# A gated cross-attention and FP4 feed-forward block: probabilities split to f16 and transposed by transfers, scale parts on the Pool engine

## What was changed

The normalised f32 probabilities in `se` are converted to f16 by ScalarE (`prob_hi`), and VectorE subtracts that from the f32 value for the low part (`prob_low`), for eight heads at a time. SyncE transposes both parts by one transfer per eight heads (`probs_t`). `attend` does three f16 matmuls per head (high x high, high x low, low x high); the values are split once per batch. `se` has one buffer where it had two. The f32 transposes of TensorE and the copies of ScalarE are gone. The block scales are split by the Pool engine (`scale_parts`), the two products with the scale parts are one operation, and the two halves of a quantised operand are transposed by one transfer. The order of stages is new on every engine.

```diff
-        se = sb("se", [P, 2, 2048])
+        se = sb("se", [P, 2048])
-        pT = sb("pT", [P, H, P])
+        ph = sb("ph", [P, 2, 2, H // 2, P], F16)
+        pT = sb("pT", [P, 2, 2, H // 2, P], F16)
...
@@ quantise (VectorE)
             def parts():
-                if row is not None:
-                    done(nc.vector.tensor_reduce(row[:, 0:1], scale, AX.X, ALU.max))
...
-                done(nc.vector.tensor_scalar(sf, scale, fac[0], fac[1], ALU.mult, ALU.mult))
-                after()
-                done(nc.vector.tensor_scalar(c9, sf, SPLIT9, None, ALU.mult))
-                after()
-                done(nc.vector.tensor_tensor(d9, c9, sf, ALU.subtract))
-                after()
-                done(nc.vector.tensor_tensor(sp[:, 0, :], c9, d9, ALU.subtract))
-                after()
-                done(nc.vector.tensor_tensor(sp[:, 1, :], sf, sp[:, 0, :], ALU.subtract))
+                done(nc.vector.tensor_reduce(row[:, 0:1], scale, AX.X, ALU.max))
...
             def products():
                 after()
-                done(nc.vector.tensor_tensor(lo3, hi3, over(sp[:, 1, :]), ALU.mult))
-                after()
-                done(nc.vector.tensor_tensor(hi3, hi3, over(sp[:, 0, :]), ALU.mult))
+                ve.wait_ge(parted, T.at(PARTS, PARTS))
+                done(nc.vector.tensor_tensor(both, grid3.unsqueeze(1).to_broadcast([P, 2, BLOCK, nb]),
+                                             sp[:, :, :].unsqueeze(2).to_broadcast([P, 2, BLOCK, nb]), ALU.mult))
@@ SyncE
-                        for s, y in enumerate((hh, hl)):
-                            sp.dma_start_transpose(hT[:, s::2, :], y[:, :]).then_inc(ht_in[s], 16)
+                        sp.dma_start_transpose(hT[:, :, :], hhl[:, :, :].rearrange("p s n -> p (s n)"))\
+                            .then_inc(ht_in, 16)
+                def probs_t(u):
+                    N = T + 2
+                    if steps_of(N):
+                        sp.wait_ge(pl_ok, N.at(2, u + 1))
+                        hold()
+                        if (N + -1).begun():
+                            sp.wait_ge(pv_pe, (N + -1).at(1, 1))
+                            hold()
...
+                        sp.dma_start_transpose(pT[:, u, :, :, :].rearrange("p s h r -> p (s h) r"),
+                                               ph[:, u, :, :, :].rearrange("p s h r -> p (s h r)"))\
+                            .then_inc(pt_in[u], 16)
...
-                    side(); loads(); store(); keys(); queries(); hidden_t(); quantised_t()
+                    loads(); side(); store(); keys(); queries(); hidden_t(); probs_t(0); probs_t(1)
+                    quantised_t()
@@ Pool
+            def scale_parts(T, ready, parted, sc, sp, fac):
+                scale, sf, c9, d9 = (sc[:, i, :] for i in (1, 3, 4, 5))
+                po.wait_ge(*ready)
+                pool.tensor_scalar(sf, scale, fac[0], fac[1], ALU.mult, ALU.mult).then_inc(parted, 1)
+                po.wait_ge(parted, T.at(PARTS, 1))
+                pool.tensor_scalar(c9, sf, SPLIT9, None, ALU.mult).then_inc(parted, 1)
+                po.wait_ge(parted, T.at(PARTS, 2))
+                pool.tensor_tensor(d9, c9, sf, ALU.subtract).then_inc(parted, 1)
+                po.wait_ge(parted, T.at(PARTS, 3))
+                pool.tensor_tensor(sp[:, 0, :], c9, d9, ALU.subtract).then_inc(parted, 1)
+                po.wait_ge(parted, T.at(PARTS, 4))
+                pool.tensor_tensor(sp[:, 1, :], sf, sp[:, 0, :], ALU.subtract).then_inc(parted, 1)
...
-                    softmax(0); queries_low(); mask_term(); softmax(1); norm2(); norm1(); softmax(2)
-                    softmax(3); keys_values_low()
+                    softmax(0); softmax(1); softmax(2); mask_term(); queries_low(); hidden_parts(); norm1()
+                    norm2(); softmax(3); row_parts(); keys_values_low()
@@ ScalarE
-                    exps(0); prob_out(0); prob_out(1); exps(1); prob_out(2); prob_out(3); hidden_magnitude()
-                    queries(); attention_hi(); weights(0); silu(0); silu(1); silu(2); silu(3); exps(2)
-                    weights(1); weights(2); exps(3); weights(3); row_magnitude(); rows_hi(); silu(4); silu(5)
-                    context_hi(); keys()
+                    exps(0); weights(0); exps(1); weights(1); exps(2); exps(3); attention_hi(); queries()
+                    silu(0); hidden_magnitude(); silu(1); prob_hi(0); silu(2); silu(3); values_hi(); rows_hi()
+                    silu(4); prob_hi(1); context_hi(); weights(2); row_magnitude(); weights(3); silu(5); keys()
@@ VectorE
+                def prob_low(u):
+                    if not steps_of(N):
+                        return
+                    ve.wait_ge(ph_ok, N.at(2, u + 1))
+                    vec.tensor_tensor(ph[:, u, 1, :, 0:SK],
+                                      se[:, 8 * u * SK:8 * (u + 1) * SK].rearrange("p (h k) -> p h k", k=SK),
+                                      ph[:, u, 0, :, 0:SK], ALU.subtract).then_inc(pl_ok, 1)
...
-                    hidden_scales(); output(); h_values(); inverse(0); h_parts(); h_rounding(); inverse(1)
-                    attention_low(); h_to_grid(); mult(0); rows_in(); mult(1); middle(); middle_norm()
-                    weights(0); h_products(); mult(2); weights(1); rows_normal(); normal2(); weights(2)
-                    row_scales(); mult(3); x_values(); maxima(0); maxima(1); x_parts(); x_rounding()
-                    rows_low(); x_to_grid(); mult(4); x_products(); values_f32(); context_low(); maxima(2)
-                    inverse(2); mult(5); maxima(3); weights(3); inverse(3)
+                    inverse(0); inverse(1); output(); hidden_scales(); inverse(2); attention_low(); h_values()
+                    h_row(); weights(0); rows_in(); weights(1); mult(0); middle(); h_rounding(); mult(1)
+                    h_to_grid(); rows_normal(); h_products(); middle_norm(); mult(2); prob_low(0); values_f32()
+                    normal2(); inverse(3); row_scales(); mult(3); x_values(); mult(4); maxima(0); values_low()
+                    x_rounding(); context_low(); prob_low(1); weights(2); x_to_grid(); maxima(1); weights(3)
+                    rows_low(); mult(5); x_products(); maxima(2); maxima(3)
@@ TensorE
-                    for i in range(4):
-                        j = 4 * u + i
-                        last = mm(ps_a[32 * i:32 * i + 32, u * P:(u + 1) * P], v32[0:SK, DH * j:DH * j + DH],
-                                  pT[0:SK, j, :], start=True, stop=True)
+                    for k, (v, p) in enumerate(((vhi, 0), (vhi, 1), (vlo, 0))):
+                        for i in range(4):
+                            j = 4 * u + i
+                            last = mm(ps_a[32 * i:32 * i + 32, u * P:(u + 1) * P], v[0:SK, DH * j:DH * j + DH],
+                                      pT[0:SK, u // 2, p, j % 8, :], start=k == 0, stop=k == 2)
...
-                    prob(0); prob(1); query_projection(); weights(0); prob(2); prob(3); f1(0); attend(0)
-                    weights(1); attend(1); attend(2); attend(3); f1(1); output_projection(); weights(2); f1(2)
-                    f1(3); f1(4); scores(0); scores(1); rows_t(); keys_values(); weights(3); f1(5); context_t()
-                    scores(2); scores(3); down(0, 0, 4); down(1, 4, 8); down(2, 8, IT)
+                    query_projection(); attend(0); attend(1); attend(2); weights(0); weights(1); attend(3)
+                    f1(0); output_projection(); f1(1); f1(2); keys_values(); context_t(); rows_t(); f1(3)
+                    f1(4); scores(0); f1(5); weights(2); scores(1); down(0, 0, 4); scores(2); down(1, 4, 8)
+                    scores(3); weights(3); down(2, 8, IT)
```

More of the change, by code:

```diff
@@ L165, in program @@
         xv, xa = sb("xv", [P, D]), xn2
-        xh, xl = sb("xh", [P, D], F16), sb("xl", [P, D], F16)
+        xhl = sb("xhl", [P, 2, D], F16)
+        xh, xl = xhl[:, 0, :], xhl[:, 1, :]
         xsc = sb("xsc", [P, 6, XB])
@@ L172, in program @@
         ha = sb("ha", [P, I])
-        hh, hl = sb("hh", [P, I], F16), sb("hl", [P, I], F16)
+        hhl = sb("hhl", [P, 2, I], F16)
+        hh, hl = hhl[:, 0, :], hhl[:, 1, :]
         hsc = sb("hsc", [P, 6, HB])
@@ L194, in program @@
         GB, DB = GT * XB, KT * HB
-        flat_p = pT[:, :, :].rearrange("p h r -> p (h r)")
+        flat_p = pT[:, :, :, :, :].rearrange("p u s h r -> p (u s h r)").bitcast(F32)
         g_scale, g_inv0 = flat_p[:, 0:GB], flat_p[:, GB:2 * GB]
@@ L260, in program @@
         rd_ok, pg_ok, pr_ok = sem("rd_ok"), sem("pg_ok"), sem("pr_ok")
-        pt_pe, pt_out = sem("pt_pe"), sem("pt_out")
+        pad_ok = sem("pad_ok")
+        ph_ok, pl_ok = sem("ph_ok"), sem("pl_ok")
+        pt_in = [sem(f"pt_in{i}") for i in range(2)]
         pv_pe, at_hi, at_lo = sem("pv_pe"), sem("at_hi"), sem("at_lo")
@@ L264, in program @@
         ln2, rs2 = sem("ln2"), sem("rs2")
-        xq_step, xq_abs = sem("xq_step"), sem("xq_abs")
-        xqt_in = [sem(f"xqt_in{i}") for i in range(2)]
```

(126 more changed lines are left out.)

81 lines of the change are left out of this document (42 added, 39 removed).

## The program it belongs to

```
x: (16, 512, 512) f32    ctx: (16, 120, 512)    group_prob: (16, 512, 120)    mask: (16, 512, 120)
q, k, v = layernorm(x) @ wq + bq, ctx @ wk + bk, ctx @ wv + bv        # 16 heads of 32
p   = softmax(q k^T / sqrt(32) + (1 - mask) * -1e9) * group_prob      # per head, 512 x 120
x   = x + tanh(g_xattn) * ((p @ v) @ wo + bo)
xq  = fp4(layernorm(x))         # blocks of 16: scale = max|x| / 6, values on the grid 0 .. 6
h   = silu(xq @ fp4(w_gate)^T) * (xq @ fp4(w_up)^T)                   # 1408 wide
out = x + tanh(g_ffn) * (fp4(h) @ fp4(w_down)^T)
```

## Where the time went without the edit

| what | value |
|---|---|
| median of 3 runs | 2309.19 us (2307.94 to 2311.71) |
| profiled execution: time / span | 2313.13 us / 2311.3 us |
| granted clock of TensorE, mean | 0.978 of full speed |
| PE busy | 2115.5 us (92%) |
| DVE busy | 2092.0 us (91%) |
| ACT busy | 1434.5 us (62%) |
| POOL busy | 1008.3 us (44%) |
| q1, transfers: share of 16 DMA engines | 32.7% |
| chain that ended last | PE 83%, DVE 9%, SP's queue 4% |

### Its profile

One profiled execution on the slowest core, in us unless ns is written; L12 is line 12 of the kernel. 1 busy time (PEld: TensorE's weight loads), 2 busy tenths in 40 slices (PEclk: granted clock), 3 DMA queues, 4 the chain that ended last, 5 costly groups with the idle time before them and its releaser, 6 DMA issues.

```text
span 2311.3 us, 48006 instructions
## 1 busy us (share of the span) xinstructions
PE 2115.5 (92%) x16200; PEld 1253.9 (54%) x16200; DVE 2092.0 (91%) x5482; ACT 1434.5 (62%) x3666; POOL 1008.3 (44%) x864
## 2 busy tenths in 40 slices
PE   0346999999999999999999999999999999999996
PEld 0234555565555655555555655555555555565542
DVE  6997999999999999999999999999999999898994
ACT  2455766666666766666666766666666766575630
POOL 2223444444545444444545444444545444444420
PEclk9967999999999999999999999999999999999998
DMA  7011233333332333333333333333433333333221
GB/s 250 10 23 27 60 71 64 72 64 72 67 71 61 75 70 66 72 63 72 67 71 63 74 70 67 71 63 71 69 68 64 71 70 65 62 71 67 57 47 39
DMA packets 438789, 155.88 MB, mean 67 GB/s; under 512 B 414608, under 2 KB 414608, under 8 KB 438544
## 3 DMA queue, kind: packets, MB, share of 16 engines
q1 hardware_dynamic: 438544, 152.82, 32.7%
HBM read 41.95 MB, written 16.78 MB: 25 GB/s over the span
## 4 chain that ended last, share of the span: by engine, by line
PE 83%; DVE 9%; SPq 4%; issue 2%; DMA 2%; ACT 1%; POOL 0%; DVEq 0%; ACTq 0%
PE ps_f L1203 12%; PE ps_f L1205 12%; PE ps_f L1204 12%; PE ps_d L1203 9%; PE ps_d L1205 8%; PE ps_d L1204 8%; PE ps_a L1299 3%; PE ps_p L1204 2%; PE ps_p L1205 2%; PE ps_p L1203 2%; PE ps_s L1277 2%; PE ps_t L1277 2%; PE ps_s L1317 2%; PE ps_t L1374 1%; PE ps_a L1203 1%
## 5 line engine op out<-in xcount | busy, mean ns | idle before, releaser
L1203 PE MATMUL ps_f<-WGU,xqT 128*128 128x512 f16 (+1 forms) x1536 | 556.3, 362 | 3.6 <-DVE h L1023 3.6
L1205 PE MATMUL ps_f<-WGU,xqT 128*128 128x512 f16 (+1 forms) x1536 | 555.6, 362 | 0.0
L1204 PE MATMUL ps_f<-WGU,xqT 128*128 128x512 f16 (+1 forms) x1536 | 555.5, 362 | 0.0
L572 POOL TENSOR_TENSOR se<-se,rden 128x480 f32<-128x480 f32 x256 | 253.7, 991 | 592.5 <-DVE rden L1073 573.2
L700 ACT ACTIVATE sg<-ps_f,un 128x256 f32<-128x256 f32 (+1 forms) x384 | 166.3, 454 | 441.4 <-PE ps_f L1205 437.6
L723 ACT ACTIVATE se<-se,nmax 128x120 f32<-128x120 f32 x1024 | 389.7, 384 | 1.5
L568 POOL TENSOR_TENSOR se<-se,gp 128x480 f32<-128x480 f32 x256 | 310.0, 1211 | 138.9 <-ACT se L723 138.9
L1203 PE MATMUL ps_d<-WD,ha 128*128 128x512 f16 x704 | 269.1, 382 | 32.7 <-issue 16.4
L1204 PE MATMUL ps_d<-WD,ha 128*128 128x512 f16 x704 | 269.1, 382 | 0.0
L1205 PE MATMUL ps_d<-WD,ha 128*128 128x512 f16 x704 | 269.0, 382 | 0.0
L1203 PEld LDWEIGHTS ps_f<-WGU,xqT 128*128 128x128 f16 x1536 | 150.3, 98 | 157.5 <-issue 13.0
(11 more groups left out here) (182 smaller groups left out, 4747.7 us busy)
## 6 DMA issues: line engine op xcount, KB each, us to landing
xin<-in_x SPq DMA_DIRECT2D x64, 256.0 KB, 2.8
qs<-qhi SPq DMA_DIRECT2D x512, 32.0 KB, 1.9
out_rows<-x SPq DMA_DIRECT2D x64, 256.0 KB, 2.3
qs<-qlo SPq DMA_DIRECT2D x256, 32.0 KB, 1.9
cx<-in_ctx SPq DMA_DIRECT2D x16, 240.0 KB, 3.4
mraw<-in_mask_BxSxS_ik SPq DMA_DIRECT2D x64, 60.0 KB, 1.9
gp<-in_fside_BxSxS SPq DMA_DIRECT2D x64, 60.0 KB, 2.0
ks<-khi SPq DMA_DIRECT2D x128, 30.0 KB, 1.9
```

Source lines behind the costliest of these rows:

```text
L572: pool.tensor_tensor(e, e, rden[:, r, 4 * u:4 * u + 4].unsqueeze(2) .to_broadcast([P, 4, SK]), ALU.mult).then_inc(pr_ok, 1)
L1203: mm(out_, a[0], b[0], start=first, stop=False)
L1204: mm(out_, a[0], b[1], start=False, stop=False)
L1205: return mm(out_, a[1], b[0], start=False, stop=last)
```

## Timing with the edit

The kernel now needs 2.5% less time.

The changed kernel takes 2252.26 us (median of 4 runs, 2249.07 to 2254.39), the kernel before beside it 2310.24 us. The ratio is 0.9749, with a 95% interval of 0.9732 to 0.9766: 58 us less.

A forecast was written before the change was run, and what follows sets the result against it. TensorE and VectorE were taken to share the limit, with VectorE deciding how much gain arrives. It sheds 0.65 us per tile, 0.85 with better fitting orders; 65 x 0.85 = 55 us less gives 2254 us, range 2195 to 2312.

The forecast's parts named there:

- TensorE is full before, and loses about 1.8 us of transposes per tile: TensorE, busy 397.09 of 400 us, loses sixteen f32 transposes per tile, about 1.8 us, and could run a tile in 30.5.
- VectorE loses 2.6 us per tile of scale parts and gains two subtractions of 1.15 us: On VectorE, ten scale-part operations go, 2.6 us per tile; two subtractions of 960 elements come, 2.3 us for both.
- The rival, 1.8 ns per element: VectorE's two subtractions take 3.4 us per tile, kernel about 2340 us; slower by over 0.2% was given 0.17.
- The merged products save 0.1 us: On VectorE, merging the products with the scale parts saves some 0.1 us per tile.
- Pool takes ten small operations without setting the pace: Pool takes the ten scale-part operations into 210 us of idle time in 400 and should not set the pace.
- the sum: VectorE per tile: minus 2.6 us scale parts, 0.4 waits, 0.1 merged products; plus 2.3 subtractions, 0.15 value split; sheds 0.65.
- the terms without the waits: VectorE's forecast changes per tile, leaving out some 0.4 us for waits on itself; they give 0.25 us shed.
- VectorE sheds 0.65 us per tile with its waits: VectorE's total relief per tile, about 0.65 us, including perhaps 0.4 us of waits on itself.
- the orders give 0.2 more: Better fitting orders of stages raise the kernel's gain per tile from VectorE's 0.65 us to some 0.85.
- The added transfers have most of a tile in hand: The transfers the change adds have most of a tile's time to spare.

## Afterwards

### Why the prediction was right

2254 us were forecast, with a range of 2195 to 2312, and 2252.3 measured. The main cause is that two engines had to be relieved at once. TensorE lost the sixteen f32 transposes of the probabilities per tile, and VectorE lost the ten operations on the scale parts, which made room for the two new subtractions; the tile fell from 32.59 to 31.40 us (middle 52 tiles). Both halves were tried. The kernel before with the scale parts on Pool and nothing else took 2308.4 us, no gain (ratio 0.9993): VectorE fell from 373 to 351 busy us in 400, but TensorE stayed full at 399. The changed kernel with the scale parts back on VectorE took 2390.5 us, 138 more than the change and 80 more than the kernel before. The changed kernel with sixteen f32 transposes added to TensorE took 2309.1 us, and all of the gain was gone.

In the traces the gain divides so: TensorE's busy time per tile fell by 1.81 us, from 32.29 to 30.48, and 0.62 us of that went into new idle time (0.30 before, 0.92 after), which leaves 1.19 us.

Point by point:

- *TensorE is full before, and loses about 1.8 us of transposes per tile, with attends as long as before; it could then run a tile in about 30.5 us.* Right: its busy time fell by 1.81 us to 30.48. Sixteen added transposes lengthened a TensorE-bound tile by 1.7 us (31.4 to 33.1). The attends came out a little shorter, 55.2 us in all where they took 70.5, or 0.86 us per tile against 1.10.
- *VectorE loses 2.6 us per tile of scale parts and gains two subtractions of 1.15 us.* Right: the subtraction measured 1156 ns. The rival, 1.8 ns per element, did not occur; it came out at 1.2.
- *The merged products save 0.1 us.* Too small: the products of h and of x took 167.3 us in four groups before and take 147.3 in two, 0.3 us per tile.
- *Pool takes ten small operations without setting the pace.* Right for the pace: VectorE idled 1.5 us in all for Pool's parts ahead of the products of h. But VectorE paid elsewhere: the normalisation of x grew from 556 to 1244 ns, 44 us in all, or 0.7 us per tile that no term of the sum held. The moved operations were not the reason, as it kept 555 ns in the kernel before with the scale parts alone on Pool; the new order of stages was, which puts the normalisation behind the start of one of Pool's products. With that product moved ahead of the norms it took 554 ns again, though the kernel as a whole then took 2279.6 us in its one run, as the first norm came later. VectorE's busy time fell by 14.5 us (0.23 per tile), where the terms without the waits gave 0.25, so this agreement is partly luck. Added up one by one its operations even take 14 us more than before, and the busy time is less because they overlap each other more.
- *VectorE sheds 0.65 us per tile with its waits, the orders give 0.2 more, and so VectorE alone decides how much of TensorE's room arrives.* This step failed, though the sum came out. With the two subtractions cut to 8 elements each, VectorE had 1.2 us per tile less to do, and the time fell by 9 us only (2243.6 us). Three limits take turns. In the two tiles of four that project keys or values TensorE sets the pace: it is never idle in them, and they take 31.4 us in the change and with the subtractions cut, 33.1 with TensorE's extra transposes. In the other two TensorE is idle for 1.23 and 2.45 us of a tile, and in the changed kernel most of that is waiting for VectorE (31.5 us of some 44 between 400 and 2000 us). In the tile that sends the keys SyncE's queue comes next: 24 small transfers stand ahead of the transpose of h, and with the subtractions cut TensorE idles up to 2.8 us for it. With eight of those transfers left out as well, that tile fell from 31.9 to 30.5 us, the others did not move, and the kernel took 2222.4 us. This limit is older than the change: TensorE waited 13.1 us for the transposed h between 400 and 2000 us in the kernel before, and waits 12.1 in the changed one.
- *The added transfers have most of a tile in hand.* Right: between 400 and 2000 us TensorE never waits for the transposed probabilities.

That the forecast came within 2 us is thus in part luck: it took the whole gain from VectorE's relief and 0.2 us for the orders, which no row supports, while three limits take turns.

What stays open is what removing VectorE's waits or those for SyncE's queue alone would give in the changed kernel: the shorter key transfers were run with VectorE already relieved, not alone. Nor was the change tried with the old orders of stages, so what the orders are worth is not shown.

### What to carry to other kernels

When two engines are both over 90% busy, price a change on both, and ask for each kind of step which of them binds: here relief of VectorE alone was worth nothing (ratio 0.9993), and of both 58 us. A step that recurs every fourth tile can have a limit of its own, so split the time per tile by kind, and the idle time of the busiest engine with it, before forecasting from means. A new order of stages is not free: look at which operations of VectorE and Pool then run beside each other, and which of the two begins first. In a single transfer queue, count what is issued ahead of the transfer that the busiest engine waits for, also where the profile puts a gap down to "issue".

### What the runs showed of the hardware

- Where a VectorE and a Pool operation slow each other in these traces, it is mostly the one that begins second that is stretched. VectorE's normalisation of 512 f32 elements took 0.54 us with Pool's add beginning 0.16 us after it, and 1.42 us when it began 0.78 us after Pool's product of 480 elements; when that product was moved away, it took 0.54 again. A VectorE operation of 1408 elements with two inputs, which then began 0.14 us behind the moved product, went from 1619 to 2457 ns. VectorE's subtraction of 960 elements, which begins 0.29 us ahead of the product, kept 1.15 us, and the product grew from 1.2 to 1.9. Pool's add of 512 elements, behind the start of VectorE's merged product of h, took 2514 ns on average and 1489 before. Not every pair does it: VectorE's reduction of 512 elements, which began 0.41 us behind the same add in the kernel before, took 687 ns, and 686 in the changed kernel, where that add is not beside it. The Trainium skill, "GPSIMD Engine Reference", Specifications, says that the two engines share their SBUF interfaces and contend when VectorE works in a two-port mode or has two SBUF inputs; the traces agree for the operation of 1408 elements, which has two such inputs; that the normalisation, with one, runs in a two-port mode is not shown by them.
- A subtraction of f32 and f16 to f16 over 960 elements costs 1156 ns on VectorE, in line with the slope between 32 and 88 elements (192 and 251 ns).
- Small transfers of 30 or 32 KB left SyncE's queue some 0.64 us apart (four in 2.53 us); 24 of them held what stood behind them for 16.7 us (1003.95 to 1020.63).
- 48 f16 attends of 32 columns of weights take less of TensorE than the 32 f32 passes: 55.2 us busy in all, where it was 70.5. TensorE's rows of the kernel before, then of the change (start, us, count):

```profile
997.17 1.08 PE L1299 MATMUL ps_a<-pT,v 120*32 120x128 f32 x32
```

```profile
1007.33 0.29 PE L1341 MATMUL ps_a<-pT,vhi 120*32 120x128 f16 x8
1007.46 0.23 PE L1341 MATMUL ps_a<-pT,vlo 120*32 120x128 f16 x4
1007.51 0.28 PE L1341 MATMUL ps_a<-pT,vhi 120*32 120x128 f16 x8
```

In the change a group of twelve starts every 0.18 us (1007.33 to 1007.51).
